# Feed-forward in pairs of tiles: seven-product down projection, and transposes moved to DMA

## The chip, the cores and the metric

One Trainium2 chip, all 8 cores, each with one of the 8 sequences of 4096 rows. Nothing is exchanged between cores. The metric is the device time of the slowest core in microseconds.

## The reference, cut to what matters

A layer of gated delta-rule attention, then a feed-forward layer on quantized values. Only the latter is touched. Per row of x1 (the normalized sum of input and attention):

```python
def _weight_quant(w):                      # codes -1, 0, 1
    scale = 1.0 / clip(mean(abs(w)), 1e-05)
    return clip(round(w * scale), -1.0, 1.0) / scale
def _act_quant(x):                         # codes -128 .. 127, one scale a row
    scale = 127.0 / clip(max(abs(x), axis=-1, keepdims=True), 1e-05)
    return clip(round(x * scale), -128.0, 127.0) / scale
gate = silu(_act_quant(x) @ _weight_quant(w_gate).T)     # 1024 -> 4096
up = _act_quant(x) @ _weight_quant(w_up).T               # 1024 -> 4096
y = _act_quant(gate * up) @ _weight_quant(w_down).T      # 4096 -> 1024
out = layernorm(x + y)
```

## The kernel before, in words

The program has two stages. The first (up to about 1460 us) does the attention, writes x1 to DRAM (`x1_d`) and, beside it, turns the three weight matrices to codes of -1, 0, 1 in fp8 and stores them in DRAM (`w8_d`). The second, the feed-forward stage, has all codes in SBUF and runs over 32 tiles of 128 rows (`NTT`). Each engine's instructions are written out by hand in order; semaphores are the only tie between engines.

For tile t TensorE (`pe_ffn`) computes eight steps `cc` of 512 inner columns (`pe_gu`): 8 matmuls for gate and 8 for up, each with a 128x128 piece of the transposed codes of x (bf16, `xqfm`) as weights and 512 columns of fp8 codes moving. Between them stand the transposes: after steps 0 to 3 a quarter of the codes of h of the tile before (`pe_ht`, 8 transposes of 128x128 into a PSUM bank), and after step 5 the codes of x of the next tile (`pe_xt`). ScalarE copies each quarter out of PSUM (`a_ht`, `a_xt`). After step 7 comes the down product of the tile before (`pe_down`): 32 inner pieces times 2 halves of 512 output columns, 64 matmuls.

ScalarE applies silu to a gate step; VectorE (`v_h`) multiplies with the up step into `h2` and takes the row's largest magnitude. After step 7 VectorE makes the scale (`v_hquant`), ScalarE adds the rounding constant to h in quarters, VectorE subtracts it and writes `hq` in bf16. VectorE also quantizes the next tile's x after step 3 (`v_xquant`), and at the end of a tile adds the down product to x1 (`v_post`), with statistics, and normalizes later (`v_norm`). GpSimd (`pool_ffn`) only takes the power -1/2 of the variance.

SyncE issues the loads of x1 (`sync_x1g`, three buffers), the load of the down codes as one transfer of 4 MB, and the stores of the output, in that order (`sync_ffn`). In the first stage it also issues, once a tile, a transposing transfer of `hn` (128x1024 bf16) into `hnfm`.

## Time and profile before

| | |
|---|---|
| median of 3 runs | 2878.84 us (2874.79 to 2975.54) |
| profiled execution, slowest core (5) | 2882.9 us span; its own time is this span |
| all 8 cores of it | 2859.0 to 2882.9 us |
| granted TensorE clock, mean of core 5 | 0.964 |
| TensorE matmul busy | 2615.0 us, 91% |
| VectorE / ScalarE / GpSimd busy | 1756.3 / 1397.8 / 758.2 us |
| feed-forward stage | from the first gate matmul at 1472.4 us to the end |

Times in the rows are microseconds from the start of the span unless they are marked ns. PE is TensorE's matmuls, PEld its weight loads, DVE VectorE, ACT ScalarE, POOL GpSimd, SPq the queue of SyncE. A row of the timeline merges like instructions that follow one another, with their count behind x; an idle time before it and who ended it stand in square brackets.

### The profile page before, as it was taken

The numbers are of one execution on the slowest core, as the hardware profiler recorded it, in microseconds if no ns is written. First come the engines' busy times: TensorE is split into PE (matmuls) and PEld (weight loads), VectorE is DVE, ScalarE is ACT, GpSimd is POOL, SyncE is SP. The second block draws the span as 40 slices with busy tenths as digits, with TensorE's granted clock in tenths as the row PEclk, the third lists the DMA queues.
The fourth block names the chain that finished last, engine by engine and source line by source line (L and its number), as shares of the span: only waits on it lengthen the run. The fifth ranks groups of instructions, "written<-read, shape, count | busy, mean of one in ns | idle before, by whom it ended". The sixth has DMA issues, their size and how long they took to land.

```text
span 2882.9 us, 79508 instructions; the slowest of 8 cores (2859.0 to 2882.9 us)
## 1 busy us (share of the span) xinstructions
PE 2615.0 (91%) x30918; PEld 1532.3 (53%) x30918; DVE 1756.3 (61%) x3058; ACT 1397.8 (48%) x1893; POOL 758.2 (26%) x726
## 2 busy tenths in 40 slices
PE   5888989888888888886569999999999999999998
PEld 3566666666666666664324444444444444444444
DVE  2467677877777878887745445445445445445453
ACT  3667667766766677665323333333333333333332
POOL 2445546655565555554200000000000000000000
PEclk8899999999999999998679999999999999999999
DMA  9344344544434444533620000000000000000000
GB/s 185 104 119 114 98 120 128 129 117 135 130 119 127 128 130 109 144 112 106 202 95 16 30 23 23 30 23 23 30 16 30 30 15 30 30 15 30 29 17 23
DMA packets 101562, 224.38 MB, mean 78 GB/s; under 512 B 41808, under 2 KB 54224, under 8 KB 100560
## 3 DMA queue, kind: packets, MB, share of 16 engines
q1 hardware_dynamic: 97312, 203.51, 23.2%
...
## 4 chain that ended last, share of the span: by engine, by line
PE 83%; DVE 7%; issue 6%; DMA 1%; ACT 1%; POOL 0%; DVEq 0%; POOLq 0%; ACTq 0%; SPq 0%
PE Fp L1054 15%; PE Fp L1074 15%; PE Fp L1061 15%; PE Gp L719 7%; PE Fp L897 5%; PE Gp L749 5%; PE Gp L862 4%; PE Gp L736 3%; PE Fp L905 2%; PE Gp L791 2%; PE Gp L1042 2%; DVE x1t L1261 1%; PE Fp L935 1%; PE Fp L924 1%; DVE Sb L1218 1%
## 5 line engine op out<-in xcount | busy, mean ns | idle before, releaser
L1054 PE MATMUL Fp<-wg,xqfm 128*128 128x512 fp8e4 x2048 | 485.5, 380 | 1.3 <-ACT xqfm L1633 1.3
L1061 PE MATMUL Fp<-wu,xqfm 128*128 128x512 fp8e4 x2048 | 484.2, 379 | 0.0
L1648 ACT ACTIVATE sil<-Fp,xsc 128x512 f32<-128x512 f32 x256 | 175.8, 687 | 561.7 <-PE Fp L1054 561.7
L1074 PE MATMUL Fp<-wd,hqfm 128*128 128x512 fp8e4 x2048 | 447.2, 379 | 0.0
L1378 DVE SCALAR_TENSOR_TENSOR h<-Fp,xsc,sil 128x512 f32<-128x512 f32 x256 | 191.9, 750 | 371.3 <-PE Fp L1061 368.5
L700 POOL TENSOR_TENSOR lnv<-lnv,mhalf 128x1 f32<-128x1 f32 x32 | 17.5, 548 | 1404.8 <-DVE lnv L1418 1404.8
L1061 PEld LDWEIGHTS Fp<-wu,xqfm 128*128 128x128 bf16 x2048 | 200.6, 98 | 242.3 <-issue 1.1
L1074 PEld LDWEIGHTS Fp<-wd,hqfm 128*128 128x128 bf16 x2048 | 200.3, 98 | 241.4
L1054 PEld LDWEIGHTS Fp<-wg,xqfm 128*128 128x128 bf16 x2048 | 194.1, 98 | 207.3 <-issue 3.1
L719 PE MATMUL Gp<-xfm,wqkvT 128*128 128x256 bf16 x2048 | 252.0, 277 | 39.4 <-ACT qkvs L1491 25.3
L719 PEld LDWEIGHTS Gp<-xfm,wqkvT 128*128 128x128 bf16 x2048 | 193.7, 99 | 70.8 <-issue 42.8
L1637 ACT ACTIVATE hqfm<-Gp 128x1024 bf16<-128x1024 bf16 x128 | 130.8, 1024 | 181.9 <-PE Gp L1042 181.9
L1656 ACT ACTIVATE h<-h,mgc,hsc 128x1024 f32<-128x1024 f32 x128 | 148.4, 1229 | 110.0 <-DVE hsc L1392 110.0
L1167 DVE CAST NY<-Fp 128x512 bf16<-128x512 f32 x192 | 132.1, 688 | 100.4 <-PE Fp L905 100.2
L1383 DVE TENSOR_REDUCE hmx<-h 128x1 f32<-128x512 f32 x256 | 175.4, 685 | 27.1 <-DVE h L1378 0.9
L897 PEld LDWEIGHTS Fp<-NY,Nt 64*64 64x64 bf16 x4096 | 114.8, 109 | 114.9 <-issue 111.8
L897 PE MATMUL Fp<-NY,Nt 64*64 64x128 bf16 (+1 forms) x4096 | 152.5, 214 | 24.0 <-DVE NY L1168 20.7
L1468 ACT ACTIVATE Nt<-Fp 128x512 bf16<-128x512 f32 x256 | 153.0, 598 | 40.2 <-PE Fp L905 38.2
L736 PE MATMUL Gp<-raw,diag 128*128 128x256 bf16 x1024 | 137.7, 277 | 20.8 <-DVE Mt L1188 6.8
L862 PE MATMUL Gp<-woutT,hnfm 128*128 128x512 bf16 x512 | 133.0, 407 | 19.4 <-DMA hnfm<-hn 19.4
L1407 DVE SCALAR_TENSOR_TENSOR ot<-Fp,hsc,x1g 128x512 f32<-128x512 f32 x32 | 24.0, 750 | 200.1 <-PE Fp L1074 200.1
L749 PE MATMUL Gp<-wzT,xfm 128*128 128x512 bf16 x512 | 140.1, 424 | 5.2 <-issue 2.4
...
## 6 DMA issues: line engine op xcount, KB each, us to landing
...
w8s<-w8o SPq DMA_DIRECT2D x96, 128.0 KB, 3.7
...
```

What stands on the lines that cost most here:

```text
L719: r = e.matmul(ps[:, o * 256:(o + 1) * 256], lhsT=wqkvT[:, c:c + 128], rhs=xf2(g, ic), start=(ic == 0), stop=(ic == 7))
L736: r = e.matmul(ps[:, o * 256:(o + 1) * 256], lhsT=diag[:, (oc * 4 + j) * 128:(oc * 4 + j + 1) * 128], rhs=raw[:, oc * 260 + 1 + j: oc * 26 ...
L749: r = e.matmul(gbank(u), lhsT=xf(tau, ic), rhs=wzT[:, zc * 4096 + ic * 512: zc * 4096 + (ic + 1) * 512], start=(ic == 0), stop=(ic == 7))
L862: r = e.matmul(gbank(u), lhsT=hnfm[:, m * 128:(m + 1) * 128], rhs=woutT[:, oc2 * 4096 + m * 512: oc2 * 4096 + (m + 1) * 512], start=(m == ...
L897: r = e.matmul(o, lhsT=n_t, rhs=mv, start=True, stop=True)
L1054: r = e.matmul(psg, lhsT=xqfm[:, xb + ic * 128: xb + (ic + 1) * 128], rhs=wg8[:, ic * INNER + cc * 512: ic * INNER + (cc + 1) * 512], star ...
L1061: r = e.matmul(psu, lhsT=xqfm[:, xb + ic * 128: xb + (ic + 1) * 128], rhs=wu8[:, ic * INNER + cc * 512: ic * INNER + (cc + 1) * 512], star ...
L1074: r = e.matmul(psolA if oc == 0 else psolB, lhsT=hqfm[:, kk * 128:(kk + 1) * 128], rhs=wd8[:, kk * 1024 + oc * 512: kk * 1024 + (oc + 1) * ...
L1378: e.scalar_tensor_tensor(out=h2[:, cc * 512:(cc + 1) * 512], in0=psu, scalar=xsc[:, 5 + 2 * (t % 2):6 + 2 * (t % 2)], in1=sil[:, (cc % 2) ...
L1383: e.tensor_reduce(out=hmx[:, cc:cc + 1], in_=h2[:, cc * 512:(cc + 1) * 512], axis=AX.X, op=ALU.max, apply_absolute_value=True).then_inc(s_ ...
L1468: e.activation(out=Nt[:, w * 512:(w + 1) * 512], in_=Fbank(4 + w), func=AF.Identity).then_inc(s_ra[w], 1)
L1648: e.activation(out=sil[:, (cc % 2) * 512:(cc % 2) * 512 + 512], in_=psg, func=AF.Silu, scale=xsc[:, 4 + 2 * (t % 2):5 + 2 * (t % 2)]).then ...
```

## The change

Two tiles a (even) and b (odd) form a pair. With the codes of h transposed, a's first 2048 inner positions are A11, its last A12, b's A21 and A22; the down codes are four quarters wd11 to wd22 (inner half, output half). Seven products of 16 matmuls give the four output blocks; the sums that Strassen's scheme needs stay whole numbers that bf16 and fp8 hold exactly. Products are accumulated in PSUM: psolA holds M5, then + M3 (block 12), then + M6; psolB M2, + M4 (block 21), + M7. The last pair is computed with eight products. The order on TensorE: even tile of pair p: step 0, M3 of pair p-1, steps 1 to 7, then M2, M1, M4, M6, M7 of pair p-1; odd tile: steps 0 to 7, then M5 of pair p.

The codes of x and of h are transposed by DMAs that SyncE issues, five a tile, in place of TensorE and ScalarE's copies. The down codes are loaded as four quarters with pieces of 512 bytes; GpSimd makes five sums of quarters once. The residual x1 is loaded a second time, straight into the output buffer. The diff, cut to its core:

```diff
+    def quarter(k, n):
+        return w8_d[2, :, k * 16384:(k + 1) * 16384].rearrange("p (k n c) -> p n k c", k=16, n=2)[:, n]
+    def sync_xq(e, t):
+        e.wait_ge(s_xq, t + 1)
+        if t >= 2:
+            e.wait_ge(s_up, 8 * (t - 1))
+        e.dma_start(out=xqfm[...], in_=xq[:], transpose=True).then_inc(s_xqf[t % 2], 16)
+        sync_x1g(e, t + 2)
+    def sync_hq(e, t, q):
+        e.wait_ge(s_hq, 4 * t + q + 1)
+        if t % 2 == 0 and p >= 1:
+            if q == 0:
+                e.wait_ge(s_m[3], p)
+                e.wait_ge(s_as, 5 * p)
+            elif q == 2:
+                e.wait_ge(s_m[7], p)
+        buf = ((A11, A12), (A21, A22))[t % 2][q // 2]
+        e.dma_start(out=buf[...], in_=hq[:, q * 1024:(q + 1) * 1024], transpose=True).then_inc(...)
     def sync_ffn(e):
-                e.dma_start(out=wd8[:], in_=w8_d[2]).then_inc(s_w8l[2], 16)
...
+        sync_x1g(e, 0)
+        sync_x1g(e, 1)
+        sync_xq(e, 0)
+        wait_codes_stored(e, 2)
+        for n, (b, k, c) in enumerate(((wd11, 0, 0), (wd12, 0, 1), (wd21, 1, 0), (wd22, 1, 1))):
+            e.dma_start(out=b[:].rearrange("p (k c) -> p k c", k=16), in_=quarter(k, c)).then_inc(s_wdl[n], 16)
+        for i in range(2):
+            sync_residual(e, 0, i)
+        for t in range(NTT):
+            if t % 2 == 1 and t >= 3:
+                p = (t - 3) // 2
+                sync_store(e, p)
+                for i in (1, 0):
+                    e.wait_ge(s_out[i], 16 * (p + 1))
+                    sync_residual(e, p + 1, i)
+            sync_xq(e, t + 1)
+            for q in range(4):
+                sync_hq(e, t, q)
+        sync_store(e, NP - 1)
...
+    def pool_wsum(e, out, a, b, op):
+        for c in range(8):
+            r = e.tensor_tensor(out=out[:, c * 1024:(c + 1) * 1024], in0=a[...], in1=b[...], op=op, saturate=False)
+        r.then_inc(s_ws, 1)
     def pool_ffn(e):
+        for n in range(4):
+            e.wait_ge(s_wdl[n], 16)
+        pool_wsum(e, wdsum6, wd11, wd12, ALU.add)
+        pool_wsum(e, wd12, wd12, wd22, ALU.subtract)
+        pool_wsum(e, wdsum1, wd11, wd22, ALU.add)
+        pool_wsum(e, wdsum7, wd21, wd22, ALU.add)
+        pool_wsum(e, wd21, wd21, wd11, ALU.subtract)
...
-    def pe_xt(e, t):        # and pe_ht, pe_down, a_xt, a_ht: removed
+    def down_mm(e, bank, a, b, first):
+        for k in range(16):
+            r = e.matmul(bank, lhsT=a[:, k * 128:(k + 1) * 128], rhs=b[:, k * 512:(k + 1) * 512],
+                         start=(first and k == 0), stop=(k == 15), skip_group_check=True)
+    def pe_M5(e, p):
+        e.wait_ge(s_as, 5 * p + 1)
+        down_mm(e, psolA, A51, wd22, True).then_inc(s_m[5], 1)
+    def pe_M3(e, p):
+        e.wait_ge(s_ws, 2)
+        e.wait_ge(s_s5, p + 1)
+        down_mm(e, psolA, A11, wd12, False).then_inc(s_m[3], 1)
+    def pe_rest(e, p):
+        e.wait_ge(s_as, 5 * p + 2)
+        down_mm(e, psolB, A2s, wd11, True).then_inc(s_m[2], 1)
+        e.wait_ge(s_as, 5 * p + 3)
+        e.wait_ge(s_ws, 5)
+        down_mm(e, psolC, A51, wdsum1, True).then_inc(s_m[1], 1)
+        e.wait_ge(s_w, p + 1)
+        down_mm(e, psolB, A22, wd21, False).then_inc(s_m[4], 1)
+        e.wait_ge(s_as, 5 * p + 4)
+        e.wait_ge(s_c[12], p + 1)
+        down_mm(e, psolA, A21, wdsum6, False).then_inc(s_m[6], 1)
+        e.wait_ge(s_as, 5 * p + 5)
+        e.wait_ge(s_c[21], p + 1)
+        down_mm(e, psolB, A12, wdsum7, False).then_inc(s_m[7], 1)
...
     def pe_ffn(e):
         for t in range(NTT):
+            e.wait_ge(s_xqf[t % 2], 16 * (p + 1))
             for cc in range(8):
                 pe_gu(e, t, cc)
+                if t % 2 == 0 and p >= 1 and cc == 0:
+                    pe_M3(e, p - 1)
+            if t == NTT - 1:
+                pe_last_a(e, p)      # blocks 12 and 11 of the last pair, 64 matmuls
+                pe_last_b(e, p)      # waits for sum2; blocks 21 and 22, 64 matmuls
+            elif t % 2 == 1:
+                pe_M5(e, p)
+            elif p >= 1:
+                pe_rest(e, p - 1)
...
+    # v_sum5: A51 = A11 + A12;  v_sum2: A2s = A21 + A22
+    # v_sums: A51 = A11 + A22, A21 -= A11, A12 -= A22 (128x2048 bf16 each)
     def v_ffn(e):
         v_xquant(e, 0)
         for t in range(NTT):
+            rest = t % 2 == 0 and p >= 1
             for cc in range(8):
                 v_h(e, t, cc)
+                if rest and cc == 1:
+                    e.wait_ge(s_m[3], p)
+                    v_down(e, 2 * p - 2, 12, psolA)
+                if cc == 3:
+                    v_xquant(e, t + 1)
+                if rest and cc == 4:
+                    v_sum2(e, p - 1)
+                if rest and cc == 5:
+                    v_sums(e, p - 1)
+                if t % 2 == 1 and p >= 1 and cc < 2:
+                    v_norm(e, p - 1, 1 - cc)
+                if t % 2 == 1 and cc == 6:
+                    v_sum5(e, p)
+            v_hscale(e, t)
+            v_hq(e, t, 0)
+            if rest:
+                v_M2M5(e, p - 1)     # Mv = psolB + M5s
+            for q in range(1, 4):
+                v_hq(e, t, q)
+            if rest:
+                v_M1(e, p - 1)       # Mv = psolC - Mv
+                e.wait_ge(s_m[4], p)
+                v_down(e, 2 * p - 1, 21, psolB)
+                v_block22(e, p - 1)  # z22 = psolA + Mv after M6, then v_down
+                v_post(e, p - 1, 1)
+                v_block11(e, p - 1)  # z11 = psolB + Mv after M7, then v_down
+                v_post(e, p - 1, 0)
...
     def s_ffn(e):
             e.wait_ge(s_sc, t + 1)
+            a_hq(e, t, 0)
+            a_hq(e, t, 1)
+            if t % 2 == 1 and t < NTT - 1:
+                a_M5(e, t // 2)      # M5s = psolA, 128x512, after M5
+            a_hq(e, t, 2)
+            a_hq(e, t, 3)
```

## Rows read from the trace of the kernel before

**Rows 1.** The page, busy time, share of the span and instructions of each engine.
```profile
PE 2615.0 (91%) x30918; PEld 1532.3 (53%) x30918; DVE 1756.3 (61%) x3058; ACT 1397.8 (48%) x1893; POOL 758.2 (26%) x726
```

**Rows 2.** Table by stretches: length, each engine's busy time, clock, DMA share, GB/s.
```profile
0.00:1447.00 1447.00, 1207.81 (x23478) 856.77 (x23479) 1059.79 (x1803) 907.72 (x1347) 739.87 (x692) 0.94 0.47 128
...
2200.00:2400.00 200.00, 200.00 (x1070) 96.52 (x1069) 100.67 (x181) 69.24 (x78) 2.74 (x5) 1.00 0.07 27
```

**Rows 3.** Timeline of PE: start and length in us, operation, count in brackets.
```profile
2320.05 13.98 PE L1074 MATMUL Fp<-wd,hqfm 128*128 128x512 fp8e4 x64
2333.86 1.89 PE L1054 MATMUL Fp<-wg,xqfm 128*128 128x512 fp8e4 x8
...
2337.32 0.61 PE L1042 MATMUL Gp<-identB,hq 128*128 128x128 bf16 x8
2337.76 1.89 PE L1054 MATMUL Fp<-wg,xqfm 128*128 128x512 fp8e4 x8
...
2363.72 13.98 PE L1074 MATMUL Fp<-wd,hqfm 128*128 128x512 fp8e4 x64
```

**Rows 4.** Groups by line and shape, VectorE: busy us, mean ns, idle before, releaser.
```profile
L1378 DVE SCALAR_TENSOR_TENSOR h<-Fp,xsc,sil 128x512 f32<-128x512 f32 x255 | 191.2, 750 | 363.0 <-PE Fp L1061 360.3 <-issue 0.4
...
L1383 DVE TENSOR_REDUCE hmx<-h 128x1 f32<-128x512 f32 x255 | 174.8, 685 | 27.0 <-DVE h L1378 0.9
...
L1398 DVE TENSOR_SCALAR hq<-h 128x1024 bf16<-128x1024 f32 x128 | 88.8, 694 | 86.4 <-ACT h L1656 86.2
...
L1261 DVE TENSOR_TENSOR x1t<-Gp,x1t 128x512 f32<-128x512 f32 x60 | 41.0, 684 | 10.0 <-PE Gp L862 10.0
```

**Rows 5.** The same view: VectorE with two bf16 inputs, and GpSimd.
```profile
L1194 DVE TENSOR_TENSOR N<-KKs,Eb 128x512 bf16<-128x512 bf16 x58 | 41.9, 722 | 10.4 <-DVE Mt L1188 10.4
...
L607 POOL TENSOR_TENSOR NY<-I,N 128x1024 bf16<-128x1024 bf16 x32 | 68.5, 2140 | 150.1 <-PE Fp L924 148.5 <-DVE N L1194 1.6
...
L620 POOL TENSOR_TENSOR KL<-ktm,EX 128x1024 bf16<-128x1024 bf16 x32 | 61.9, 1934 | 0.0
```

**Rows 6.** The page's DMA queue, then landing of x1g<-x1s, then of hnfm<-hn.
```profile
q1 hardware_dynamic: 97312, 203.51, 23.2%
...
DMA to landing us min/median/max: 3.1/3.2/16.5
...
DMA to landing us min/median/max: 3.0/5.2/6.7
```

**Rows 7.** Timeline, all engines, start of the feed-forward stage.
```profile
1460.84 0.32 SPq L498 DMA_DIRECT2D x1g<-x1s  x1
...
1466.46 1.22 DVE L1357 TENSOR_REDUCE xsc<-x1g 128x1 f32<-128x1024 f32 x1 [10.77 <-DMA x1g<-x1s]
...
1469.28 0.69 DVE L1369 TENSOR_SCALAR xq<-xqy 128x1024 bf16<-128x1024 f32 x1 [0.17 <-DVE xqy L1365]
...
1472.40 3.57 PE L1054 MATMUL Fp<-wg,xqfm 128*128 128x512 fp8e4 x8 [1.26 <-ACT xqfm L1633]
```

**Rows 8.** Timeline, all engines, the last tile and the end.
```profile
2843.68 13.98 PE L1074 MATMUL Fp<-wd,hqfm 128*128 128x512 fp8e4 x64
2844.02 0.75 DVE L1378 SCALAR_TENSOR_TENSOR h<-Fp,xsc,sil 128x512 f32<-128x512 f32 x1 [1.92 <-PE Fp L1061]
...
2846.40 4.64 ACT L1656 ACTIVATE h<-h,mgc,hsc 128x1024 f32<-128x1024 f32 x4 [3.44 <-DVE hsc L1392]
2847.74 0.69 DVE L1398 TENSOR_SCALAR hq<-h 128x1024 bf16<-128x1024 f32 x1 [1.38 <-ACT h L1656]
...
2851.14 0.69 DVE L1398 TENSOR_SCALAR hq<-h 128x1024 bf16<-128x1024 f32 x1 [0.44 <-ACT h L1656]
...
2857.50 1.06 PE L1042 MATMUL Gp<-identB,hq 128*128 128x128 bf16 x16
...
2860.73 13.98 PE L1074 MATMUL Fp<-wd,hqfm 128*128 128x512 fp8e4 x64
...
2874.95 0.75 DVE L1407 SCALAR_TENSOR_TENSOR ot<-Fp,hsc,x1g 128x512 f32<-128x512 f32 x1 [12.06 <-PE Fp L1074]
...
2879.12 0.81 DVE L1424 TENSOR_SCALAR ot<-ot,lnv 128x1024 f32<-128x1024 f32 x1 [0.80 <-POOL lnv L700]
```

More of the change, by code:

```diff
@@ L269, in build_nc @@
     ot = [sB("ot%d" % i, [128, 1024], F32) for i in range(2)]
-    bst = sB("bst", [128, 12], F32)
-    lnv = sB("lnv", [128, 8], F32)
+    M5s = sB("M5s", [128, 512], F32)
+    Mv = sB("Mv", [128, 512], F32)
+    z22 = sB("z22", [128, 512], F32)
+    z11 = sB("z11", [128, 512], F32)
+    bst = [sB("bsto%d" % i, [128, 12], F32) for i in range(2)]
+    lnv = [sB("lnvo%d" % i, [128, 6], F32) for i in range(2)]
     esB.close()
@@ new lines, in v_sum2, with v_sums, v_down @@
+    def v_sum2(e, p):
+        e.wait_ge(s_hqf[1][0], 32 * (p + 1))
+        e.wait_ge(s_hqf[1][1], 32 * (p + 1))
+        if p >= 1:
+            e.wait_ge(s_m[2], p)
+        v_sum(e, A2s, A21, A22, ALU.add)
+    def v_sums(e, p):
+        e.wait_ge(s_m[5], p + 1)
+        v_sum(e, A51, A11, A22, ALU.add)
+        v_sum(e, A21, A21, A11, ALU.subtract)
+        v_sum(e, A12, A12, A22, ALU.subtract)
+    def v_down(e, t, c, src):
+        i = t % 2
+        o = ot[i][:, (c % 10 - 1) * 512:(c % 10) * 512]
+        e.wait_ge(s_xo[i], 16 * (t // 2 + 1))
+        e.scalar_tensor_tensor(out=o, in0=src, scalar=hsc[:, 4 + t % 4:5 + t % 4], in1=o, op0=ALU.mult,
+                               op1=ALU.add).then_inc(s_c[c], 1)
@@ new lines, in v_M2M5, with v_M1, v_block22 @@
+    def v_M2M5(e, p):
+        e.wait_ge(s_m[2], p + 1)
+        e.wait_ge(s_s5, p + 1)
+        e.tensor_tensor(out=Mv[:], in0=psolB, in1=M5s[:], op=ALU.add).then_inc(s_w, 1)
+    def v_M1(e, p):
+        e.wait_ge(s_m[1], p + 1)
+        e.wait_ge(s_w, p + 1)
+        e.tensor_tensor(out=Mv[:], in0=psolC, in1=Mv[:], op=ALU.subtract).then_inc(s_v, 1)
+    def v_block22(e, p):
+        e.wait_ge(s_m[6], p + 1)
+        e.wait_ge(s_v, p + 1)
+        e.tensor_tensor(out=z22[:], in0=psolA, in1=Mv[:], op=ALU.add).then_inc(s_z[22], 1)
+        e.wait_ge(s_z[22], p + 1)
+        v_down(e, 2 * p + 1, 22, z22[:])
@@ new lines, in v_block11, with v_bn2, v_post @@
+    def v_block11(e, p):
+        e.wait_ge(s_m[7], p + 1)
+        e.tensor_tensor(out=z11[:], in0=psolB, in1=Mv[:], op=ALU.add).then_inc(s_z[11], 1)
+        e.wait_ge(s_z[11], p + 1)
+        v_down(e, 2 * p, 11, z11[:])
+    def v_bn2(e, p, i):
+        for c in range(2):
+            e.wait_ge(s_c[10 * (i + 1) + c + 1], p + 1)
+            e.bn_stats(out=bst[i][:, 6 * c:6 * c + 6], in_=ot[i][:, c * 512:(c + 1) * 512]).then_inc(s_ob[i], 1)
+    def v_post(e, p, i):
+        v_bn2(e, p, i)
+        e.wait_ge(s_ob[i], 2 * p + 2)
+        e.bn_aggr(out=lnv[i][:, 0:2], in_=bst[i][:])
@@ L1649, in s_ffn @@
                              scale=xsc[:, 4 + 2 * (t % 2):5 + 2 * (t % 2)]).then_inc(s_sil, 1)
-                if t >= 1 and cc < 4:
-                    a_ht(e, t - 1, cc)
-                if t + 1 < NTT and cc == 5:
-                    a_xt(e, t + 1)
             e.wait_ge(s_sc, t + 1)
-            for q in range(4):
-                e.activation(out=h2[:, q * 1024:(q + 1) * 1024], in_=h2[:, q * 1024:(q + 1) * 1024], func=AF.Identity,
-                             scale=hsc[:, 2:3], bias=mgc[:, 0:1]).then_inc(s_ya, 1)
-        for q in range(4):
-            a_ht(e, NTT - 1, q)
+            a_hq(e, t, 0)
[4 more added lines that the diff above has]
+            a_hq(e, t, 3)
     with es:
```

251 lines of the change are left out of this document (129 added, 122 removed).

## The prediction

> **What bounds the kernel now.** I read the busy times of the page first: TensorE (PE) is busy for 91% of the span and no other engine for more than 61% [rows 1]. That average mixes two stages, so I then read the table by stretches. In the feed-forward stage, from 1472 us on, PE is busy for 200.00 of 200 us at a granted clock of 1.00, VectorE (DVE) for about half, ScalarE (ACT) for a third, GpSimd (POOL) for nothing, and the DMA engines at 7%, where the stage before has 47% [rows 2]. The timeline of PE shows what the 200 us consist of. From one down product to the next are 43.67 us (2320.05 to 2363.72), without a gap: 64 down matmuls take 13.81 us (2320.05 to 2333.86), a group of eight gate or up matmuls about 1.73, a group of eight transposes 0.44 to 0.45 (2337.32 to 2337.76, here 0.445), and the tile has 16 groups of the former and 5 of the latter: 13.81 + 27.63 + 2.23 = 43.67 [rows 3]. So one 512-column matmul is worth 0.216 us, and whatever leaves PE's list in this stage leaves the time, as long as no other engine becomes late. The profiled execution's span is 2882.9 us; the sums are made against it, and the median of the three runs (2878.84) lies 4.1 below it.
>
> **Removed from PE.** (1) The transposes: 5 groups a tile. Of 160, 155 lie in the gapless part (the first of x and the last four of h lie in the gaps at the two ends, costed below): 155 x 0.445 = 69.0 us. (2) Strassen: a pair needs 7 x 16 = 112 matmuls in place of 128. Pairs 0 to 14 save 16 each, the last pair is computed with 8 products: 15 x 16 x 0.216 = 51.8 us. Operands stay bf16 against fp8 with 512 columns, and eight matmuls in a row into one bank already run at the same 0.216 [rows 3], so I give the new order of banks no price. ACT loses 5 copies out of PSUM a tile and only gets one of M5 a pair.
>
> **Added to DVE, and whether it is late.** New for a pair: five sums of 128x2048 bf16, and four 128x512 additions with PSUM at 0.68 each, as the row of x1t<-Gp,x1t has it [rows 4]. That is 2.7 us plus the sums, on an engine that is half idle; its order decides. I lay out the even tile with T = 0 at its first gate matmul, using the gate/up step of 3.45 us, M3 of 3.45 after the first step, v_h of 1.5 (0.75 + 0.69 and a gap [rows 4]), starting 0.34 after the up product (2843.68 to 2844.02 [rows 8]), and 3.5 for the x quantization (2.82 to the start of its last operation, 0.69 for it [rows 7]). v_h of cc 3 starts at 17.6, the x quantization ends at 22.7, v_h 4 at 24.2, then sum2, v_h 5, three sums, v_h 6, v_h 7. With a sum of 1.2 us v_h 7 begins at 32.0; the scale follows 2.38 later (2844.02 to 2846.40), the first rounded quarter 1.34 + 0.7 after it (2846.40 to 2847.74, and 0.69), M2+M5 0.7 after that: 37.1 [rows 8]. PE reaches M4, which waits for it, at 31.1 + 6.9 = 38.0. So it holds, with 0.9 us to spare. M6 and M7 wait for block 12 and block 21, which are read by 13 and by about 42.2; PE gets there at 41.4 and 44.9. The last normalization inputs end at about 52.0, before v_h of the next tile is ready (48.4 + 3.8 = 52.2). In the odd tile the fifth sum runs after v_h 6 (26.0) and ends at 27.2, before M5 at 27.6, by 0.4 us. ACT copies M5 after two quarters, at 2.1 of the next tile; M3 wants it at 3.45.
> The price of one sum is not in the trace. Its ends: 2.3 us, at one element a cycle, from the only operation with two bf16 SBUF inputs (N<-KKs,Eb, 512 in 722 ns; 0.68 for 512 and 1.22 for 1024 elsewhere in these rows fit one rate [rows 4, 5, 7]); and 1.2 us, at the double rate of h's rounding (1024 in 694 ns [rows 4]). I take 1.2: N's first input is a broadcast, repeated view, whereas the new operands are 16-bit and lie in one piece. The upper end is rival B.
> The Trainium skill, "VectorE: DVE Perf Modes", section "The perf-mode tier table", gives 1224 ns for this operation on bf16 in SBUF and 2293 in fp32; by it the first sum stands. No row of this case shows it.
>
> **Added to the DMA queue.** Five transposing transfers a tile, all issued by SP. The one kind in the trace (hn, 128x1024 bf16, the same shape) takes 3.0 to 6.7 us to land, median 5.2 [rows 6]. Even one after another, the four of h take 21 us. They leave at the tile's end; the half tile that sum2 wants is needed 24 us into the next, and x's, ready at 22.7, is needed at 48 (even) or 31 (odd, ready at 19.3). SP also waits for M7 before the upper half of h (even tiles), and for the normalization and the landed store before it reloads the residual (odd tiles, at about 10 us); behind either are only transfers needed over ten us later. So: nothing a pair.
>
> **Once at the start.** x of tile 0 now turns by DMA: 5.2 in place of 2.4 us from the end of its rounding (1469.97) to the first gate matmul (1472.40 [rows 7]), so +2.8. Its load (1460.84 to 1466.46, 5.6 us [rows 7], against a median of 3.2 [rows 6]) no longer shares the queue with the 4 MB of down codes, which come later; I give back 1.8. PE starts at about 1473.4.
> The down codes now come in four quarters of 512-byte pieces, 8192 of them, then POOL makes five sums in 40 instructions. The load: not under 15 us, since the transfer queued right behind the whole 4 MB landed 16.5 after its issue, the longest of 32 [rows 6]; not over 56 us, by the queue's mean time of a packet (0.232 x 16 x 2883 / 97312 = 0.110 us, 16 in parallel). I take 20, near the lower end, as the bytes are the same, with some loss because the mean packet in that row is four times a piece. Issued at about 1471.5, behind x's transfer, it lands at 1491.5. One POOL instruction of 1024 elements takes 1.93 to 2.14 us in bf16 [rows 5]; I take 2.0 for fp8, so 80 us, ready at 1571.5. M3 of pair 0 needs 16 instructions (1523.5) at 1473.4 + 62.2 = 1535.6: in time. M1 of pair 0 needs all 40, at 1473.4 + 3 x 27.63 + 3 x 3.45 = 1566.6: PE waits 4.9 us, once.
> The Trainium skill, "GPSIMD Engine Reference", section "3.1 Elementwise — side-by-side cycle accounting", gives 4497 ns for 2048 fp32 elements, an estimate of 2.25 us for 1024. By that the wait would be 15 us.
>
> **Once at the end.** Now the last down product starts 3.2 us after the one before ended (2857.50 to 2860.73 [rows 8]). After the change the last tile's h is rounded by 35.8 of its tile (up products end at 27.6, v_h at +0.34, the last rounding starts 7.12 after that [rows 8] and takes 0.7), its transfer lands at 41, sum2 ends at 42.3, and the products before it end at 27.6 + 13.8 = 41.4: a wait of 1.0, so -2.2. Behind the last matmul two tiles' statistics and normalizations stand in a row in place of one: about 1.85 + 0.8 more, less one 0.74 and one POOL hop hidden (2874.95 to 2879.12 is 4.2 now): +1.5.
>
> **Sum.** -69.0 - 51.8 + 2.8 - 1.8 + 4.9 - 2.2 + 1.5 = -115.6: a span of 2767, and on the scale of the median 2763 us, 4.0% less.
>
> **The rivals.**
> A. The forecast, 2763; chance 0.60. Its own range is 2750 to 2785: the wait for POOL runs from 0 to about 20, and executions scatter by some 8.
> B. The sums run at one element a cycle. Four of them shift M2+M5 by 4.3 to 41.4: PE waits 3.4 us before M4, and 0.7 before M5. 15 x 4.1 = 62 us: 2825. It decides from 1.44 us a sum. For it: the only row of its kind [rows 5]; against it: that row's broadcast. Chance 0.12.
> C. POOL or the pieces are slow. At 56 us for the load and 2.14 an instruction all is ready at 1613, a wait of 46; at 3 us an instruction and 20 for the load it is 45. With the long load tile 1's x stands in the queue behind it, so 30 of the 46 would already be lost before tile 1. PE idle that long comes back at the lower clock: its first eight matmuls took 3.4 us in place of 1.73 [rows 7], so 2 more. 2805 to 2812. For it: no fp8 operation stands on POOL in the trace. Chance 0.20.
> D. Slower: transposing transfers don't overlap and get longer behind one another. A pair has ten. PE's work for a pair is 79.4 us, so the queue takes over from 7.9 us each, and undoes the gain from about 8.7. At 10 us each a pair takes 100 us: 16 x 12.6 = +202, 3081. Against it: 6.7 us was the worst of 32, where the DMA engines were at 47% [rows 2, 6]. Chance 0.05; with 0.03 left for a wait that I don't see and that costs as much as is won.
>
> **The numbers.** About 2% is what a measurement of this kernel tells from no change, so faster means under 2821. A and C lie there: 0.80. Same: B, and 0.02 of the wait unseen: 0.14. Slower: D and its last 0.01: 0.06. The range takes in A and C with their scatter, and leaves out B, D and the unseen, 0.2 together: 2750 to 2818.
>
> **What would show it.** Timeline of PE: a pair in 79.4 us without gaps, 3.45 for each product; else a gap before M4 or M5 with DVE as releaser (B, with the sum's duration at 2.3). A single gap before M1 of pair 0, released by POOL, some 5 us. Transposing transfers at 3 to 7 us to landing; sum2 never waiting for one but in the last tile. The forecast is wrong if PE shows gaps that repeat with the pairs.

## The result: 3.6% faster, 11 us above the forecast

The changed kernel took 0.9642 of the time of the kernel before, interval [0.9618, 0.9667]: 2773.41 and 2774.81 us, against a median of 2876.82 us of the kernel before beside it. Two more executions of it, at 2995 and 3000 us, had one die at a lower clock and are left out. The profiled execution took 2774.81 us, and its slowest core has a span of 2773.3 us. The forecast was 2763 us and a span of 2767; the range, 2750 to 2818, holds the result, and case A's own, 2750 to 2785, does too.

Busy times of the changed kernel (busy us, share of the span, instructions):

```profile
PE 2493.7 (90%) x29398; PEld 1438.6 (52%) x29398; DVE 1906.5 (69%) x3163; ACT 1240.2 (45%) x1748; POOL 844.3 (30%) x766
```

Against [rows 1], PE lost 1520 instructions: 160 x 8 transposes and 15 x 16 matmuls. A steady pair, in the timeline of PE (start and length in us, operation, count):

```profile
2310.84 1.89 PE L1109 MATMUL Fp<-wg,xqfm 128*128 128x512 fp8e4 x8
...
2338.46 3.62 PE L1123 MATMUL Fp<-wd,A 128*128 128x512 fp8e4 x16
2341.91 1.89 PE L1109 MATMUL Fp<-wg,xqfm 128*128 128x512 fp8e4 x8
...
2376.45 3.62 PE L1123 MATMUL Gp<-wdsum,A 128*128 128x512 fp8e4 x16
2379.90 3.62 PE L1123 MATMUL Fp<-wd,A 128*128 128x512 fp8e4 x16
...
2390.26 1.89 PE L1109 MATMUL Fp<-wg,xqfm 128*128 128x512 fp8e4 x8
```

From the first gate matmul of one even tile to that of the next are 79.42 us, where the kernel before needs 2 x 43.67 = 87.34 [rows 3]. The table by stretches shows no gap in it and a granted clock of 1.00; the first stretch of the stage looks different (start and end; length, then the busy time of PE, PEld, DVE, ACT and POOL; clock; DMA share; GB/s):

```profile
1480.00:1512.00 32.00, 24.84 (x114) 10.79 (x112) 26.50 (x27) 9.22 (x11) 27.07 (x13) 0.98 0.44 115
1512.00:1516.00 4.00, 3.68 (x9) 1.35 (x10) 2.20 (x4) 0.69 (x1) 4.00 (x3) 0.50 0.29 66
1516.00:1596.00 80.00, 73.24 (x321) 31.79 (x320) 63.23 (x72) 18.58 (x22) 53.85 (x26) 0.95 0.18 40
...
2310.84:2390.26 79.42, 79.42 (x369) 36.02 (x368) 51.09 (x86) 20.64 (x25) 1.10 (x2) 1.00 0.28 74
```

So the steady state came out as computed, and what is missing was lost once, in the first 120 us, while POOL adds the weights. The timeline of PE there shows its gaps (in brackets: idle before, and what ended it):

```profile
1466.23 3.57 PE L1109 MATMUL Fp<-wg,xqfm 128*128 128x512 fp8e4 x8 [19.24 <-DMA xqfm<-xq]
1492.66 1.89 PE L1116 MATMUL Fp<-wu,xqfm 128*128 128x512 fp8e4 x8 [1.95 <-DVE h L1477]
...
1505.90 1.89 PE L1109 MATMUL Fp<-wg,xqfm 128*128 128x512 fp8e4 x8 [1.00 <-ACT sil L1828]
...
1512.32 3.57 PE L1116 MATMUL Fp<-wu,xqfm 128*128 128x512 fp8e4 x8 [4.53 <-DVE h L1477]
1515.68 2.96 PE L1109 MATMUL Fp<-wg,xqfm 128*128 128x512 fp8e4 x8
...
1532.65 3.57 PE L1116 MATMUL Fp<-wu,xqfm 128*128 128x512 fp8e4 x8 [3.65 <-DVE h L1477]
1536.01 3.03 PE L1109 MATMUL Fp<-wg,xqfm 128*128 128x512 fp8e4 x8
...
1572.07 1.89 PE L1116 MATMUL Fp<-wu,xqfm 128*128 128x512 fp8e4 x8 [1.64 <-DVE h L1477]
...
1580.70 3.62 PE L1123 MATMUL Gp<-wdsum,A 128*128 128x512 fp8e4 x16
1585.64 3.61 PE L1123 MATMUL Fp<-wd,A 128*128 128x512 fp8e4 x16 [1.32 <-DVE Mv L1534]
```

Not one of them is released by POOL. The product that the forecast let wait for POOL, M1 (line Gp<-wdsum), starts at 1580.70 without a wait: the last weight sum had ended at 1569.85. The releaser is DVE each time but for the gap of 1.00, which ends with ACT's `sil` and is there in every kernel below whose x is turned by DMA, and the timeline of DVE and POOL in the same stretch says why:

```profile
1484.93 16.64 POOL L765 TENSOR_TENSOR wdsum<-wd 128x1024 fp8e4<-128x1024 fp8e4 x8 [34.65 <-DMA wd<-w8s]
...
1487.09 2.35 DVE L1463 TENSOR_SCALAR x1g<-x1g,xsc 128x1024 f32<-128x1024 f32 x1
1489.61 2.24 DVE L1468 TENSOR_SCALAR xq<-x1g 128x1024 bf16<-128x1024 f32 x1 [0.17 <-DVE x1g L1463]
1491.77 0.74 DVE L1477 SCALAR_TENSOR_TENSOR h<-Fp,xsc,sil 128x512 f32<-128x512 f32 x1
...
1501.52 17.55 POOL L765 TENSOR_TENSOR wd<-wd 128x1024 fp8e4<-128x1024 fp8e4 x8
1501.89 9.42 DVE L1498 TENSOR_SCALAR hq<-h 128x1024 bf16<-128x1024 f32 x4 [0.30 <-ACT h L1811]
...
2363.04 0.75 DVE L1463 TENSOR_SCALAR x1g<-x1g,xsc 128x1024 f32<-128x1024 f32 x1
```

The scaling of x takes 2.35 us while POOL works and 0.75 in a steady tile; rounding x takes 2.24, and the four quarters of h 9.42 in a row, where one took 0.694 before [rows 4]. v_h, whose one input is in PSUM, keeps its 0.74. Behind the held instructions v_h comes late, and with it PE's next up product. The excess of one instruction, 1.55 to 1.8 us (the longest rounding took 2.491), is not more than one POOL instruction of 1024 elements lasts (in the groups by line, VectorE and GpSimd from 1480 to 2780 us, 24 of them have a mean of 2173 ns):

```profile
L1498 DVE TENSOR_SCALAR hq<-h 128x1024 bf16<-128x1024 f32 x128 | 102.1, 801 | 83.3 <-ACT h L1811 83.3
...
L1502 DVE TENSOR_TENSOR A2s<-A 128x2048 bf16<-128x2048 bf16 x16 | 19.5, 1216 | 3.0 <-DMA A<-hq 3.0
...
L765 POOL TENSOR_TENSOR wdsum<-wd 128x1024 fp8e4<-128x1024 fp8e4 x24 | 51.3, 2173 | 34.7 <-DMA wd<-w8s 34.7
```

**Where the time went.** I compare the feed-forward stage alone, from its first gate matmul to the end of the span: 1472.40 to 2882.9 before, 1410.5 us; 1466.23 to 2773.3 after, 1307.1: 103.4 us less. The other 6.2 us of the span lie ahead of it, in work that the change leaves alone but for the codes' load and the turning of x; this point wanders between 1452.8 and 1472.4 over the slowest cores of all kernels here, and between 1449.1 and 1472.4 over the eight cores of the kernel before alone, so I give them no cause. For the span they were luck: the forecast had this point 1.0 later and it came 6.2 earlier, which hides 7.2 of what the stage lost, so that the span is only 6 us above its forecast. The terms that lie in the stage add up to -69.0 - 51.8 + 4.9 - 2.2 + 1.5 = -116.6. So 13.2 us are missing, and the gaps released by DVE are 13.1 (1.95 + 4.53 + 3.65 + 1.64 + 1.32). That this is the same thing is what the experiments had to show, since low clock behind the gaps must cost something too.

In the changed kernel the slowest core has the longest stage of all. Over the eight cores of the profiled execution the stage lasts 1409.9 to 1411.3 us before (mean 1410.6) and 1302.7 to 1307.1 after (mean 1304.6), so on the average core 106.0 us were gained and 10.6 are missing.

### The profile page after: what moved, and what is told of

It is laid out like the page before. It is cut to its first block, busy times and chain, and to the rows that moved or that the text cites. A ratio compares the mean times of both kernels' runs of the same rounds, so it can differ in the third digit from the quotient of the medians.

```text
span 2773.3 us, 76893 instructions; the slowest of 8 cores (2755.0 to 2773.3 us)
## 1 busy us (share of the span) xinstructions
PE 2493.7 (90%) x29398; PEld 1438.6 (52%) x29398; DVE 1906.5 (69%) x3163; ACT 1240.2 (45%) x1748; POOL 844.3 (30%) x766
## 4 chain that ended last, share of the span: by engine, by line
PE 80%; DVE 9%; issue 7%; DMA 1%; ACT 1%; DVEq 1%; POOL 0%; POOLq 0%; ACTq 0%; SPq 0%
PE Fp L1116 15%; PE Fp L1109 15%; PE Fp L1123 12%; PE Gp L798 8%; PE Fp L976 5%; PE Gp L828 5%; PE Gp L941 4%; PE Gp L815 3%; PE Gp L870 2%; PE Fp L984 2%; PE Gp L1123 2%; DVE x1t L1357 1%; PE Fp L1014 1%; PE Fp L1003 1%; DVE Sb L1314 1%
## 5 line engine op out<-in xcount | busy, mean ns | idle before, releaser
L780 POOL TENSOR_TENSOR lnvo<-lnvo,mhalf 128x1 f32<-128x1 f32 x32 | 18.0, 564 | 1181.4 <-DVE lnvo L1564 1181.4
L1109 PEld LDWEIGHTS Fp<-wg,xqfm 128*128 128x128 bf16 x2048 | 201.2, 98 | 265.6 <-issue 26.7
L1123 PE MATMUL Fp<-wd,A 128*128 128x512 fp8e4 x784 | 176.7, 379 | 1.6 <-DVE Mv L1534 1.3
L1498 DVE TENSOR_SCALAR hq<-h 128x1024 bf16<-128x1024 f32 x128 | 102.1, 801 | 83.3 <-ACT h L1811 83.3
L1670 ACT ACTIVATE qkvs<-Gp 128x512 bf16<-128x512 f32 x128 | 76.4, 597 | 120.0 <-PE Gp L815 119.4
L1123 PEld LDWEIGHTS Fp<-wd,A 128*128 128x128 bf16 x784 | 76.5, 98 | 94.8 <-issue 5.8
```

Source lines behind the costliest of these rows:

```text
L1109: r = e.matmul(psg, lhsT=xqfm[:, xb + ic * 128: xb + (ic + 1) * 128], rhs=wg8[:, ic * INNER + cc * 512: ic * INNER + (cc + 1) * 512], star ...
L1123: r = e.matmul(bank, lhsT=a[:, k * 128:(k + 1) * 128], rhs=b[:, k * 512:(k + 1) * 512], start=(first and k == 0), stop=(k == 15), skip_gro ...
```

## The experiments

All ratios are against runs of the kernel before on the same chip. "Stage" is the length just defined, on the slowest core of each kernel's own profile; where that core does not stand for the others, their figures are given.

### The two halves, and the weight sums by themselves

**transposes_only** is the kernel before with its transposes done by DMA:

```
 def sync_ffn(e):
+            if t + 1 < NTT:
+                sync_xq(e, t + 1)      # dma_start(out=xqfm..., in_=xq, transpose=True)
+            if t < NTT:
+                for q in range(4):
+                    sync_hq(e, t, q)   # into hqfm; before q == 0: wait_ge(s_dn, t)
 def pe_ffn(e):
-                if t >= 1 and cc < 4:
-                    pe_ht(e, t - 1, cc)
-                if t + 1 < NTT and cc == 5:
-                    pe_xt(e, t + 1)
```

> The kernel before with one part of the change: x and h are turned by DMAs that SyncE issues, the down product stays the 64 matmuls a tile in one loop; no weight sums. My theory: PE loses 155 groups of transposes of 0.445 us from its gapless part, the transfers land 3.1 us after issue and hide, so 69 us less: about 2808 us, ratio 0.976, a tile in 41.4 us. GpSimd is idle, so VectorE's rounding stays at 0.69 us and the first tiles have no gap. Rival (the gaps of the first three tiles come from the transposing DMAs or from SyncE's queue): the same gaps before the up products show up here too, and the time is about 2827.

Measured: 0.9765 [0.9748, 0.9782]; stage 1342.8 us, 67.7 less than before. Its waits of PE in the stage (us in total, times, longest) are, after the start, one of 2.9 us for the last tile's h and one of 1.0:

```profile
PE Fp L1074 <- DMA xqfm<-xq: 18.0, 1, 18.0
PE Fp L1094 <- DMA hqfm<-hq: 2.9, 1, 2.9
PE Fp L1074 <- ACT sil L1661: 1.0, 1, 1.0
```

The forecast's 69.0 for the transposes is right within 1.3 us. Transposing transfers wait for nothing that counts.

**strassen_only** is the changed kernel with the transposes back on PE (through one PSUM bank) and the copies back on ACT:

```
 def sync_xq(e, t):
-        e.dma_start(out=xqfm[...], in_=xq[:], transpose=True).then_inc(s_xqf[t % 2], 16)
 def pe_ffn(e):
+                if t >= 1 and cc < 4:
+                    pe_ht(e, t - 1, cc, n)
+                if t + 1 < NTT and cc == 5:
+                    pe_xt(e, t + 1, n)
```

> The changed kernel with the transposes put back on PE (through one PSUM bank) and the copies back on ScalarE; the seven products, the pairs and GpSimd's weight sums stay. My theory: 15 x 16 matmuls of 0.216 us saved (51.8), and about 17 us lost in the first three tiles where GpSimd's sums hold VectorE up: about 2842, ratio 0.988; VectorE's rounding of h takes over 2 us in tiles 0 to 2 and 0.69 after. Rival (the gaps come from the DMAs): no gaps, 2825. Third possibility: the single bank for transposes makes PE wait for ScalarE's copy, which would show as PE idle released by ACT, in every tile.

Measured: 0.9901 [0.9885, 0.9916], against 0.988 expected; stage 1385.9, only 24.6 less than before. A steady stretch of it has PE busy for 100.00 of 100 us, so the 51.8 of the products are there; 27.2 are lost again, where 17 were expected. The waits of PE name DVE for most of it (us in total, times, longest), and the same held rounding stands behind them:

```profile
PE Gp L1134 <- DVE xq L1504: 8.5, 2, 4.8
PE Gp L1142 <- ACT A L1861: 3.8, 3, 1.3
PE Gp L1147 <- DVE A2s L1538: 2.8, 1, 2.8
PE Gp L1142 <- DVE hq L1534: 2.5, 1, 2.5
...
1503.47 8.97 DVE L1534 TENSOR_SCALAR hq<-h 128x1024 bf16<-128x1024 f32 x4 [0.76 <-ACT h L1865]
```

The two halves do not add up: -67.7 and -24.6 make -92.3, together they give -103.4. With the transposes on PE, its in-order list also waits for x and h at the place of each transpose; by DMA that wait stands in SP's list, where nothing is urgent. That fits the sign, and is argued and not shown; the 11.1 us were not split further. (They are no matter of one core: by the means over eight cores the three stages are 67.7, 26.7 and 106.0 below the kernel before.)

**no_weight_sums** leaves POOL's 40 additions out; M1, M6 and M7 take wd22, wd12 and wd21 in place of the sums, so three products are computed with other weights:

```
 def pool_ffn(e):
-        pool_wsum(e, wdsum6, wd11, wd12, ALU.add)        # and the four others
+        e.tensor_tensor(out=lnv[1][:, 3:4], ...).then_inc(s_ws, 5)
-        down_mm(e, psolC, A51, wdsum1, True).then_inc(s_m[1], 1)
+        down_mm(e, psolC, A51, wd22, True).then_inc(s_m[1], 1)
```

> The changed kernel without GpSimd's five weight sums (the quarters are used in their place, so the down product is another). Theory: the sums slow VectorE's instructions that read or write SBUF through both ports (0.69 to 0.75 us become 2.2 to 2.4), which makes v_h late. Without them those last 0.7 us in tiles 0 to 2, the five gaps of PE (14.1 us) and the slow clock after them (some 3) go: about 2757, ratio 0.958. Rival (late x or contention with the 4 MB of down codes): the gaps stay, 2774.

Measured: 0.9573 [0.9552, 0.9594]; stage 1288.15, 122.35 less than before. The forecast's terms without POOL, -69.0 - 51.8 - 2.2 + 1.5, make -121.5. Apart from the start, PE has one wait left in the whole stage, and the rounding of h has a mean of 693 ns in place of 801:

```profile
PE Fp L1105 <- ACT sil L1824: 1.0, 1, 1.0
L1494 DVE TENSOR_SCALAR hq<-h 128x1024 bf16<-128x1024 f32 x128 | 88.7, 693 | 88.8 <-ACT h L1807 88.8
```

So POOL's sums cost 1307.1 - 1288.15 = 18.95 us, and they alone hold what is missing. (Over eight cores this kernel's stage is 1287.6 to 1288.4, mean 1288.0, so on the average core the sums cost 16.6.) Of the 18.95, 13.1 are the gaps, and 5.5 are the clock behind two of them: the sixteen matmuls after the gaps of 4.53 and 3.65 us took 6.15 (1512.32 to 1518.47) and 6.23 us (1532.65 to 1538.88) in place of 3.45 each, and the table above has the granted clock at 0.50, which is 1.2 GHz, in 1512 to 1516, and at a mean of 0.95 after that. That 13.2 us were missing and the gaps are 13.1 was therefore a coincidence: the loss is larger, and the forecast had counted 4.9 us of it as a wait of another kind. After the gaps of 1.95 and 1.64 the next eight took the 1.89 of full clock, 2.4 GHz.

**sums_twice** computes each sum of the codes twice on DVE, which makes a sum cost what rival B had it cost, 2.44 us:

```
 def v_sum(e, out, a, b, op):
+        e.wait_ge(s_as, n_as[0])
+        n_as[0] += 1
+        e.tensor_tensor(out=spare[:], in0=a[:], in1=b[:], op=op)
         e.tensor_tensor(out=out[:], in0=a[:], in1=b[:], op=op).then_inc(s_as, 1)
```

> The changed kernel with each of VectorE's five sums of h codes a pair done twice (first into a spare tile). It puts a sum at about 2.5 us, the end that rival B had. By the order laid out in the prediction, with the measured spare time of 1.3 us before M4 and 0.4 before M5: PE waits 3.6 to 4.3 us before M4 and 0.8 to 1.0 before M5 in each of 15 pairs, 66 to 80 us: 2840 to 2854. Rival (VectorE is busy for only 51 of 79 us of a pair, so 6 us more are absorbed): 2774.

Measured: 0.9999 [0.998, 1.0018], 2874 to 2882 us: slower than any expectation, and the whole gain is gone. Stage 1410.9, 103.8 more than in the changed kernel. The gaps lie where B put them, before M5 and before M4, in every pair:

```profile
2317.26 3.61 PE L1124 MATMUL Fp<-wd,A 128*128 128x512 fp8e4 x16 [0.89 <-DVE A L1508]
...
2362.39 6.52 PE L1124 MATMUL Fp<-wd,A 128*128 128x512 fp8e4 x16 [3.54 <-DVE Mv L1540]
...
2362.39:2366.39 4.00, 4.00 (x10) 1.48 (x11) 2.44 (x4) 1.79 (x2) 0.00 (x0) 0.50 0.58 131
```

From M4 to M4 are 85.44 us (2276.95 to 2362.39) in place of 79.42: 4.43 of gaps, where B had 3.4 + 0.7 = 4.1; 1.3 for the M4 that starts at 2276.95 and takes 4.73 us to the next product in place of 3.45, and 0.3 that a gap adds beyond its printed length, as two products in a row overlap by 0.17. B had no term for a slower M4, and this one is among the least slowed: over the fifteen pairs M4 takes 4.7 to 6.4. The one at 2362.39 has 3.54 us of idle PE before it and a granted clock of 0.50. From the first M4 to the last (1587.53 to 2794.47) are 86.21 us a pair, 6.8 more than in the changed kernel. Those fourteen pairs are 94.7 of the 103.8 us; 6.5 were lost ahead of the first M4, where DVE is held by POOL as well, and 2.6 behind the last.

### How the hold depends on the length of POOL's instructions

So far the traces fit a DVE instruction that waits for what is left of one POOL instruction. Longer pieces should then cost more and shorter ones less; the rivals stand in the expectations. One number changes:

```
 def pool_wsum(e, out, a, b, op):
-        for c in range(8):
-            r = e.tensor_tensor(out=out[:, c * 1024:(c + 1) * 1024], ...)
+        for c in range(8192 // n):     # n = 2048, 512, 256
+            r = e.tensor_tensor(out=out[:, c * n:(c + 1) * n], ...)
```

> The changed kernel with GpSimd's weight sums in 20 instructions of 2048 elements (some 4.0 us each) in place of 40 of 1024. Theory W (a VectorE instruction that uses both SBUF ports waits for the end of the GpSimd instruction that runs, and the next one of GpSimd waits for it): h's rounding in tiles 0 to 2 takes up to 4.0 + 0.3 us in place of 2.3; PE's gaps in the first three tiles double to 28 us or more, with more time at the low clock: 2790 to 2805, ratio 0.970 to 0.975. Theory S (the two engines share the port's rate, so both run slower while they overlap): the size of GpSimd's instructions doesn't matter, rounding stays at 2.3, time 2774.

> The sums in 80 instructions of 512 elements (1.04 to 1.15 us each as other sums of this size, 83 to 92 in all). Theory W: rounding up to 1.5 us, most gaps go; the sums are ready at 1568 to 1577, so a wait of 5 to 13 us before M1: 2762 to 2770, ratio 0.960 to 0.963. Theory S: 2774 or more.

> The sums in 160 instructions of 256 elements (estimate 0.55 to 0.6 us each, 88 to 96 in all). Theory W: rounding takes about 1.2 us at most, VectorE is in time, the gaps released by VectorE go. But the sums are ready only at about 1485 + 95 = 1580, and M1 of pair 0, no longer held up, is reached at 1562: PE waits there up to 18 us, released by POOL, and comes back at the low clock. Time 2768 to 2778. Theory S: rounding 2.3 as before, the gaps stay and the wait comes on top: 2785.

Measured: 0.9708 [0.9687, 0.9728] for 2048, 0.9676 [0.9655, 0.9696] for 512, 0.9814 [0.9796, 0.9831] for 256, against 0.9642 for 1024. In stages: 1324.4, 1315.0 and 1354.5, against 1307.1. Longer pieces cost more, as expected (2790 to 2805 us expected, 2789.5 and 2792.7 measured, and 29.7 us of gaps before up products); shorter ones do as well, and there theory W missed: 2781.5 and 2782.3 us for 512, where it gave at most 2770, and 2818.5 to 2823.8 for 256, where it gave at most 2778. The rounding of h as each kernel's trace has it (shortest/median/longest in ns) first follows the piece:

```profile
L1498 DVE TENSOR_SCALAR hq<-h x128: 681/694/4310, 1509.1 to 2761.3; 128x1024 bf16<-128x1024 f32 x128
```
```profile
L1498 DVE TENSOR_SCALAR hq<-h x128: 681/694/1200, 1534.6 to 2792.4; 128x1024 bf16<-128x1024 f32 x128
```

The first is pieces of 2048, 4.0 us each, the second 256, 0.62 us each; between them 512 has a longest of 1579 and 1024 of 2491. That is a wait for one POOL instruction, and its excess over 0.69 is at most one piece (3.6, 1.8, 0.9 and 0.5 us). But with 256 two other DVE instructions, of one element a partition, stand for over 30 us:

```profile
1500.71 34.00 DVE L1492 TENSOR_TENSOR hsc<-hsc,srep 128x1 f32<-128x1 f32 x1
...
1551.22 31.89 DVE L1460 TENSOR_TENSOR xsc<-xsc,srep 128x1 f32<-128x1 f32 x1
```

and PE idles for 31.84 and 30.23 us behind them. With 512 one of them does, for 24.49 us, and PE idles for 21.85. Over the eight cores, all have both of these holds with 256 (29.57 to 38.48 us), six have the one with 512 (23.44 to 25.58), and none has one with 1024 or 2048. In 34.00 us POOL ran some 55 instructions of 256 elements. So there are two effects: a wait for the instruction in progress, which shorter pieces shorten, and a lockout over many short instructions, which they bring about.

The Trainium skill, "SBUF — State Buffer", section "Who interferes with whom", says that DVE and GpSimd share one pair of SBUF ports under an exclusive lock held for a whole instruction, that the other engine blocks fully meanwhile, that a DVE instruction with two SBUF inputs is among those that take part, that a tensor_scalar can be, and that on this chip a tensor_reduce never is. With 1024 and 2048 elements the trace agrees: rounding, a tensor_scalar, takes up to 2.5 and 4.3 us in place of 0.69, and never more than one piece longer. With 256 and 512 the measurement goes beyond it, since 34.00 us are many instructions; there the measurement decides.

### Moving the first pair, and the form of the locked instruction

**first_pair_plain** computes pair 0 with eight products, so that the late sums aren't needed there; three of the five sums are needed one pair later, in pieces of 256. POOL makes the two that are needed first ahead of the others, and the last two are formed from those three before them:

```
 def pe_ffn(e):
-                pe_rest(e, p - 1)
+                pe_rest(e, p - 1) if p >= 2 else pe_first(e)   # pair 0: 8 x 16 matmuls
```

> The changed kernel, but pair 0 takes eight products like the last pair, which need only two of the five sums, so the other three are due a pair later (79 us); GpSimd's instructions have 256 elements, and two of the sums are formed from the others. It computes the same. Both theories of the loss (VectorE held up, late sums) end without it: cost 16 matmuls more (3.45 us), gain some 17 us: 2760 to 2764, ratio 0.960. If theory S holds, the gaps of tiles 0 to 2 stay: 2777.

Measured: 0.9805 [0.9764, 0.9846], stage 1360.7. The expectation missed by 2%: this was built against a wait for late sums, and there is none. On the slowest core DVE stood for 38.87 us and for 29.70 at one-element multiplications:

```profile
1485.74 38.87 DVE L1513 TENSOR_TENSOR hsc<-hsc,srep 128x1 f32<-128x1 f32 x1
```

That core is an exception: the other seven have only the first of the two (33.75 to 35.80 us) and a stage of 1326.6 to 1328.5, so the same program can have the second lockout or not.

All the lockouts so far fell on a one-element tensor_tensor. **scalar_form_256** is pool_256 with those three multiplications written as tensor_scalar, with one SBUF input and a per-partition scalar:

```
-        e.tensor_mul(out=hsc[:, 4 + t % 4:5 + t % 4], in0=hsc[:, 1:2], in1=srep[:, 2:3])
+        e.tensor_scalar(out=hsc[:, 4 + t % 4:5 + t % 4], in0=hsc[:, 1:2], scalar1=srep[:, 2:3],
+                        scalar2=None, op0=ALU.mult)
```

**first_pair_plain_scalar_256** and **first_pair_plain_scalar_1024** have both edits, with pieces of 256 and of 1024.

> pool_256 (sums in 160 instructions of 256 elements) with VectorE's three products of two one-element SBUF tiles a tile (scale times weight scale) written as tensor_scalar, the weight scale being the scalar operand. In pool_256 one such tensor_tensor waited 34.0 and another 31.9 us while GpSimd's short instructions ran on without a break. Theory P (a two-input VectorE instruction loses its turn to each next short instruction of GpSimd, one that takes both ports for a single tensor gets it after the running one): no wait over 1.2 us is left; then the sums, ready at about 1485 + 97 = 1582, are late for M1 of pair 0 (1562): one gap of about 20 us released by POOL and 2 to 3 at the low clock: 2774 to 2780, ratio 0.964 to 0.967. Theory Q (any VectorE instruction that wants the pair can starve behind short instructions): waits of tens of us move to tensor_scalar or to the h sums, 2800 or more.

> first_pair_plain (pair 0 with eight products, three of the five weight sums due a pair later, 256 elements an instruction) with the same three one-element products as tensor_scalar. Theory P: neither the wait for the port nor late sums are left: 2757 of the kernel without sums plus 3.45 for 16 matmuls plus a little: 2760 to 2765, ratio 0.959 to 0.962, the fastest so far. Theory Q: 2790 or more.

> The same with 1024 elements an instruction of GpSimd, as in the changed kernel. Each VectorE instruction that wants the pair waits up to 2.0 us again, so the gaps before the up products stay (14 us and the low clock after them) except the part that the three one-element products made (up to 5 us a tile): 2768 to 2777, ratio 0.963 to 0.966. If it is as fast as with 256, the size of the pieces is not what the gaps came from, and the one-element products alone were.

Measured: 0.9781 [0.9712, 0.9851], 0.9668 [0.9581, 0.9754] and 0.9582 [0.9526, 0.9638]; stages 1353.7, 1326.1 and 1299.0. The theory that the form of the instruction is to blame falls: the first stage is that of pool_256 (1354.5), and the second that of seven cores of first_pair_plain. In scalar_form_256 the multiplications pass, and the next instructions that need the ports are locked out instead, for just as long; the four roundings were 9.42 us with pieces of 1024:

```profile
1504.44 35.60 DVE L1501 TENSOR_SCALAR hq<-h 128x1024 bf16<-128x1024 f32 x4 [1.33 <-ACT h L1814]
...
1551.61 33.69 DVE L1465 TENSOR_SCALAR x1g<-x1g,xsc 128x1024 f32<-128x1024 f32 x1
```

Of the four roundings the first alone takes 32.47 us. So the form of an instruction moves the lockout but does not prevent it, and that there is one follows the short pieces. With 1024 there was none in the changed kernel and none here, and first_pair_plain_scalar_1024, at 2765.07 to 2770.79 us, has a shorter stage than the changed kernel on every core (1298.9 to 1301.6 against 1302.7 to 1307.1), though the intervals of the two ratios overlap. Its eight products cost 16 x 0.216 = 3.45 us, so the sums still cost it 1299.0 - 1288.15 - 3.45 = 7.4. What starts and ends a lockout stays open.

### The sums where DVE does not need the ports

If the cause is the overlap, then the same 40 instructions, at times when DVE has no instruction that shares the ports on its late path, should cost nothing. **gated_sums** is first_pair_plain_scalar_1024 with POOL's pieces in nine groups, eight of them behind a semaphore of DVE and one behind the first powers of the normalization:

```
 def pool_ffn(e):
+        for gate, value, count in ((s_xq, 2, 4), (s_hq, 4, 5), (s_xq, 3, 1), (s_hq, 8, 6), (s_as, 2, 4),
+                                   (s_hq, 12, 5), (None, 0, 7), (s_xq, 5, 1), (s_hq, 16, 7)):
+            if gate is None:
+                pool_pow(e, 0)
+            else:
+                e.wait_ge(gate, value)
+            for _ in range(count):     # pieces of 1024 elements
```

(s_xq, 2) is the rounding of tile 1's x, (s_hq, 4) that of the last quarter of tile 0's h, and so on: each group starts when DVE turns to v_h and the row maxima.

> first_pair_plain_scalar_1024 with GpSimd's 40 instructions of 1024 elements released in nine groups (4, 5, 1, 6, 4, 5, 7, 1, 7) by waits on semaphores of VectorE (x quantized, h rounded, sum2 done), so that they run while VectorE has no instruction that wants the pair of ports, and the powers of pair 0 stand between them. It computes the same. If the lock is the whole of what is left, no VectorE instruction takes over 2.6 us, nearly all rounding of tiles 0 to 3 is back at 0.7 to 0.8, and no gap before an up product is left but the 1.0 us that waits for the table load; each sum is ready before its product. Time: the kernel without sums (ratio 0.9573) plus 3.45 us (0.0012): ratio 0.958 to 0.960, 2757 to 2763 us. If the gates make the sums late, one gap released by POOL shows before M3 or the products of tile 2 or before M1 of pair 1.

Measured: 0.9584 [0.9531, 0.9637], 2758.05 to 2768.16 us; stage 1290.5, against 1288.15 + 3.45 = 1291.6 for no sums at all with eight products in pair 0. Over the eight cores it is 1290.5 to 1292.2, with a mean of 1291.5, against 1288.0 + 3.45 = 1291.5. All 40 additions are done, and they cost nothing that these traces can tell. POOL, DVE, the waits of PE from the start of the stage to 1620 us, and the rounding of h over the whole stage:

```profile
1489.10 7.90 POOL L788 TENSOR_TENSOR wd<-wd 128x1024 fp8e4<-128x1024 fp8e4 x4 [36.57 <-DVE xq L1502]
1505.47 9.86 POOL L788 TENSOR_TENSOR wd<-wd 128x1024 fp8e4<-128x1024 fp8e4 x5 [8.47 <-DVE hq L1533]
...
1516.12 0.75 DVE L1497 TENSOR_SCALAR x1g<-x1g,xsc 128x1024 f32<-128x1024 f32 x1
...
PE Fp L1124 <- DMA xqfm<-xq: 18.7, 1, 18.7
PE Fp L1124 <- ACT sil L1876: 1.0, 1, 1.0
...
L1533 DVE TENSOR_SCALAR hq<-h x128: 683/694/696, 1501.2 to 2728.4; 128x1024 bf16<-128x1024 f32 x128
```

The group of five ends at 1515.33, the scaling of x starts at 1516.12 and takes 0.75, and no rounding of h takes more than 696 ns; one rounding of x still takes 2.24 us, at 1599.93, and PE does not wait for it. By the stage this is the fastest version that computes everything: 16.6 us less than the changed kernel on the slowest core, 13.1 on the average one. Against first_pair_plain_scalar_1024 its stage is 8.5 shorter, and the 6.2 us of waits that PE has there (4.49 + 0.75 + 0.98) are gone. The intervals of the two ratios overlap, so the times alone do not tell these two apart; the stages do, since they overlap on no core (1290.5 to 1292.2 against 1298.9 to 1301.6).

## The prediction, step by step

- **What bounds the kernel, and what a matmul is worth.** Right. A pair is 79.42 us and gapless, the transposes were worth 67.7 for 69.0, and without POOL's sums the stage lost 122.35 for 121.5.
- **DVE's order.** Right, and closer than the rows could promise. A sum took 1.22 us (1.2 taken). Sum5 ends at 2338.02, M5 starts at 2338.46: 0.44 to spare (0.4). M2+M5 ends at 2378.54, M4 starts at 2379.90: 1.36 to spare (0.9).
  The Trainium skill, "VectorE: DVE Perf Modes", section "The perf-mode tier table", has 1224 ns for such a sum in bf16; the trace agrees, with a mean of 1216 ns for the 16 into A2s.
- **Rival B**'s place was right, and its point of decision not contradicted; its price, 62 us, was too small. sums_twice lost 103.8. Its gaps before M4 and M5 are 72.9 us (55.2 and 17.7), and most of the rest is M4 at a lower clock behind 3.5 us of idle PE, for which B had no term.
- **Transposing transfers.** Right that they hide; 5.2 us to landing was the price for x of tile 0 alone, and was too high. They land in a median of 2.8 us (h) and 3.1 (x), with 5.4 and 4.9 the longest. Tile 0's gate starts 3.3 us after its rounding ends (1462.91 to 1466.23), against 2.4 before: +0.9 for +2.8. Rival D, which needs 7.9 us a transfer one behind another, is ruled out.
- **The load and POOL's sums.** The sizes were right: 19.5 us from the load's issue to the first sum (20 taken), 2.1 an instruction (2.0), so rival C did not come. That all was ready at 1569.85 (1571.5 forecast) flatters the sum, as PE and the load began some 7 us early: counted from the first gate matmul the sums were ready after 103.6 us and not 98.1, 84.9 of them POOL's, which took 2.17 us an instruction in the row above against 1.97 in the undisturbed group of four in gated_sums.
- **"PE waits 4.9 us, once."** This is the step that failed. The wait for late sums did not happen; in place of it stood a loss of 18.95 us (16.6 on the average core) by another way. The forecast placed POOL's 80 us beside DVE's work and priced DVE's x quantization and rounding by [rows 4, 7], where POOL does next to nothing [rows 2]. It asked when POOL is ready, but not what POOL's being busy does to DVE. DVE's delay then carried PE past the time at which the sums were due: without the 11.77 us of gaps ahead of it, M1 would have stood at 1568.9 at the latest, ahead of the sums' 1569.85; without the 5.5 us of slow clock as well it would have stood at about 1563.4, an estimate. That the result still lies in the range of case A is luck in this respect: the range allowed up to some 20 us for PE waiting for POOL, and the loss that filled it was DVE waiting for POOL.
- **The end.** A wait of 1.0 was forecast for sum2 of the last pair, and there was none: the 64 matmuls from 2735.86 last 13.81 us, to 2749.67, where those on A2s start, and sum2 had ended at 2748.92.

The timeline of PE and DVE there, changed kernel:

```profile
2735.86 13.98 PE L1123 MATMUL Fp<-wd,A 128*128 128x512 fp8e4 x64
...
2747.69 1.23 DVE L1502 TENSOR_TENSOR A2s<-A 128x2048 bf16<-128x2048 bf16 x1 [2.95 <-DMA A<-hq]
2749.67 3.62 PE L1123 MATMUL Gp<-wd,A2s 128*128 128x512 fp8e4 x16
```

The sum for the stage was off by 13.2 us: 14.05 from that one step, and 0.85 the other way from all others.
